# New orders of steps in the first attention block and in the recurrent block of a four-block kernel

## The chip, the cores and the metric

The kernel runs on one core of a Trainium2 chip. The metric is the device time of one execution in microseconds (us); less is better. Before the change the median of three runs is 4185.63 us. All arithmetic is in float32.

## What is computed

Four blocks follow each other on x (32 batches, 128 tokens, 512 channels), each with a context ctx of the same shape:

```python
x = L0(x, ctx)  # grouped-query cross attention, 32 heads of 16, 8 kv heads; residual; layer norm
x = L1(x, ctx)  # f = softmax(phi(ctx)^T theta(x)); y = f g(x); batch norm of Wz y; + x
x = L2(x, ctx)  # RWKV-like block: layer norm, token shift, five LoRA mixes, decay w,
                #   s = k v^T + w s over 128 tokens, group norm, gate, Wo; then a channel mix (Wfk, Wfr, Wfv)
x = L3(x, ctx)  # cross attention (16 heads of 32) and an MLP with gelu

# L0, the part that phase A computes together with most of L1
q = x @ Wq + bq; k = ctx @ Wk + bk; v = ctx @ Wv + bv
attn = softmax(q k^T * scale + mask)
out = (attn @ v) @ Wo + bo + x
x1 = layernorm(out) * gamma + beta
```

## The kernel before

The program has three phases. Phase A (`phase_a`, L141) computes L0 and the products of L1 up to Wz y; phase B (`phase_b`, L737) the batch norm's application, L2, and the keys and values of L3 for its idle slots; phase C (`phase_c`) L3. The change touches A and B only.

Each phase handles two batches (a pair) in one turn; there are 16 pairs. Every engine has its own queue of instructions and goes through the same table of steps in the same order. An engine skips a step at which it has nothing to do. In A the table is `SLOTS` (L153): a name and an offset. In turn i the step ("f0", -1) works on pair i-1, and ("k", 1) on pair i+1. Turns -1, 0, 1 and 14 to 17 are unrolled and leave out absent pairs; turns 2 to 13 run in a loop of two turns each. Semaphores make an engine wait for what it needs; an engine that waits holds up everything behind it on its own queue.

Steps of A, for n = 0 to 3 (two halves of the heads for each of two batches) and g = 0, 1 (the batch of the pair): xT and cT turn x and ctx; k, v, q0, q1 project; sc(n) computes scores into `pS`, DVE adds the mask and takes the maximum, POOL subtracts it; ta(n), tb(n) turn the scores (two banks each), ACT takes the exponential; pv(n) multiplies by v and by ones, DVE inverts and multiplies; o(g) projects with Wo, DVE adds it to `xl`, to which POOL's step xb(g) has added the bias, and takes statistics; n(g) normalises (POOL, DVE, POOL) and gives x1. th(g) projects x1 and ctx to theta, g and phi; f(g) computes the 512 x 512 scores of L1 into `pS`, with DVE's maximum and ACT's exponential; fr(g) inverts the sum; fs(g) scales on ACT; fTa(g), fTb(g) turn it (two banks each); y(g) and wy(g) are the last two products.

`pS` is one buffer of four banks: the next sc or f waits until the one before is read out. All other products go through the ring `pR` of four banks, in the order of the table; a product waits until the item four places before it has been read out. A step "...x" of B starts a product whose item stands at "...y" and so takes that bank early.

SP's queue is written out apart from the table. Its turn i is, in this order: store x1 of (pair i-1, g 0); load c and x of pair i+2 (waits for xT and cT of i+1); load the mask of i+1; 32 copies of k of pair i+1 into `kexp` (L318, waits for k); store cT; load xl0 and cl0 of pair i (L329, waits for that x1 store); store wy1 of pair i-2; store x1 of (i-1, 1); load xl1 and cl1; store wy0 of pair i-1 (L338).

```python
                if has(i):
                    load_late(i, 1)
                if has(i + -1):
                    store_wy(i + -1, 0)      # wait(out(j, "wy0")), then the store
```

In B a turn has 16 slots (`SLOTS_OF`, L760); each begins with one step of the scan over tokens: for each of the two batches six levels (score products on PE; DVE or ACT puts them into `A`; POOL scales `R` and `kT` for the next level), the product and the turned result. Behind it stand the slot's other steps, with a lag: "p" is the projection for pair i+1, "l" for pair i, "f" the finish of i-1, "e" of i-2. x2, stats, whiten, n1, shift make the normalised and shifted input; h and a0, a1 the LoRA mixes, sum3, sum2, m4 the sums on POOL; td, w the decay; k, r, v, g the projections; u, ut, own the current token's own term; gn_mean, gn_var, gn_div and gate the group norm; o, stats, whiten, n2, shift, fk, fr, fv the end of the block. A norm's reciprocal root of a variance is POOL's in the step stats, and ACT's square root in gn_var.

Of the kernel before, what the change touches and what calls it, by code (L numbers as in the profile page):

```python
# [80 lines left out]
class Ring:  # L81
# [29 lines left out]
    def out(self, turn, *name):  # L111

        n = self.at[name]
        return self.emptied[self.who[n]](turn, self.nth[n])
# [26 lines left out]
def phase_a(nc, dram, stats, kept):  # L141
# [7 lines left out]
    NR = 2 * G  # L149
# [1 line left out]


    SLOTS = [  # L153
# [5 lines left out]
    ]  # L159
    OFF = {s: off for slot in SLOTS for s, off in slot}  # L160
    ITEMS = {}
# [14 lines left out]
    with ExitStack() as ctx:  # L176
# [20 lines left out]
        xT, cT, kT = sb("xT", [P, KC, TOK]), sb("cT", [P, KC, TOK]), sb("kT", [P, TOK])  # L197
# [19 lines left out]
        loaded_w, loaded_rest, held = sig("loaded_w", 0), sig("loaded_rest", 0), sig("held", 0)  # L217
# [31 lines left out]
        def take(eng, j, *name):  # L249
            eng.wait_ge(*full(j, *name))  # L250
            return pR[:, ring.bank(*name), :]
# [155 lines left out]
        def _(pe):  # L407
            pe.wait_ge(loaded_w.sem, loaded_w.seen)

            def fill(j, *name, moved=()):  # L410

                for wait in ring.ready(when(j, name), name, moved):
                    pe.wait_ge(*wait)
                return pR[:, ring.bank(*name), :]
# [46 lines left out]
            def step(j, par, s):  # L461
                g = int(s[-1]) if s[-1].isdigit() else 0
# [21 lines left out]
                elif s == "v":  # L484
# [4 lines left out]
                            mm = nc.tensor.matmul(bank[:, g * P:g * P + P], cT[:, c, g * T:g * T + T], wv[:, c, :], start=(c == 0), stop=(c == KC - 1))  # L489
                    mm.then_inc(*ring.filled.up())  # L490
                elif s[0] == "q":
                    bank = fill(j, s, moved=[("xT", 1)])
                    for m in range(2):
                        at = (2 * g + m) * P
# [135 lines left out]
        def _(dve):  # L630
# [6 lines left out]
            def step(j, par, s):  # L637
                g = int(s[-1]) if s[-1].isdigit() else 0
                if s[:2] == "sc":
                    n = g  # L640
# [22 lines left out]
                elif s[:2] == "pv":  # L663
                    n, g = g, g // 2
                    if (j + -1).exists():
                        dve.wait_ge(*full(j + -1, "o%d" % g))
                    bank = take(dve, j, s)
                    nc.vector.reciprocal(rec[:, :], bank[:, 2 * T:4 * T]).then_inc(*den_inverted.up())  # L668
                    dve.wait_ge(*den_inverted(j, n + 1))
                    nc.vector.tensor_tensor(attT[g][:, 2 * (n % 2):2 * (n % 2) + 2, :], bank[:, 0:2 * T].rearrange("p (c t) -> p c t", c=2),  # L670
# [66 lines left out]
def phase_b(nc, dram, norm, kept):  # L737
# [18 lines left out]

    LAG = {"p": 1, "l": 0, "f": -1, "e": -2}
    SLOTS_OF = [
        [("e", "fv0"), ("p", "x2"), ("l", "v0x")],
        [("e", "fv1"), ("p", "stats")],  # L760
        [("l", "u"), ("l", "v0y"), ("l", "ut")],
        [("p", "whiten"), ("f", "gn_mean"), ("p", "n1"), ("l", "v1"), ("l", "g0x"), ("f", "gn_var"), ("p", "shift")],
        [("f", "gn_div"), ("l", "g0y"), ("l", "g1x"), ("l", "g1y"), ("f", "gate")],
        [("p", "h"), ("l", "own0"), ("p", "a0")],
        [],
        [("p", "a1")],
        [("f", "o0"), ("f", "o1")],
        [("p", "td"), ("p", "sum3"), ("p", "k0x"), ("f", "stats")],
        [("p", "sum2"), ("p", "w"), ("p", "k0y"), ("p", "k1x")],
        [("f", "whiten"), ("p", "k1y"), ("f", "n2")],  # L770
        [("p", "m4"), ("p", "r0"), ("l", "own1")],
        [("f", "shift"), ("p", "r1"), ("p", "first")],
        [("p", "uk"), ("f", "fk0")],
        [("f", "fk1"), ("f", "fr0"), ("f", "fr1")],
    ]

    def fills(kind, step):
# [1586 lines left out]
```

## Time and profile before

| | us |
|---|---|
| median of 3 runs | 4185.63 |
| lowest, highest | 4185.54, 4189.92 |
| profiled execution, its own time | 4189.92 |
| span of that execution | 4187.9 |
| PE busy | 3971.5 (95%) |
| DVE, ACT, POOL busy | 2254.8, 1503.1, 1405.5 |

In the span phase A takes 0 to about 1046 us, phase B to about 2813, phase C the rest. The profile is of one execution. A row of a timeline has the start, the length, the engine, the line, the operation, what is written and read, the number of instructions merged, and in brackets the idle time before it and what ended that. SPq is SP's queue: the time there is that of issuing a DMA and not of its data.

### The profile page before, as it was taken

What the parts mean: (1) busy time and instruction counts of PE and PEld (TensorE: products, weight loads), DVE (VectorE), ACT (ScalarE), POOL (GpSimd) and SP (SyncE); (2) the same over time, 40 slices, a digit from 0 to 9 for tenths busy, and PEclk for the clock granted to TensorE, in tenths of its full rate; (3) what the DMA queues carried; (4) which work ended last, traced back from release to release, by engine and by line L of the source; (5) the groups of instructions that cost most, each with busy time, mean ns of one, the idle gap of its engine ahead of it and who ended that gap; (6) DMA issues with size and microseconds to landing.
All of it is one profiled execution on the core that took longest, in us unless ns stands there. A gap on an engine that the chain in (4) does not pass through costs nothing. (4 is left out here: it accounts for less than half of the span.)

```text
span 4187.9 us, 78498 instructions
## 1 busy us (share of the span) xinstructions
PE 3971.5 (95%) x30176; PEld 2492.2 (60%) x30176; DVE 2254.8 (54%) x2705; ACT 1503.1 (36%) x2622; POOL 1405.5 (34%) x1178
## 2 busy tenths in 40 slices
PE   6999999997999999999999999978999999999998
PEld 5666666664666666666666667644544544545443
DVE  3666666664267777766777774325433434434430
ACT  2555555554234434444344433212222322312220
POOL 2333333342254555554554553103121211211210
PEclk8999999998999999999999999988999999999999
DMA  3221222211411001000110002132011010110100
GB/s 102 77 82 65 70 79 79 67 65 66 138 70 51 31 31 41 31 31 31 34 45 33 31 31 83 71 109 109 1 42 37 5 41 3 39 42 1 42 10 10
DMA packets 123637, 212.18 MB, mean 51 GB/s; under 512 B 19296, under 2 KB 39776, under 8 KB 121760
## 3 DMA queue, kind: packets, MB, share of 16 engines
q1 hardware_dynamic: 120736, 200.80, 13.9%
q8 instruction: 279, 4.57, 0.4%
q10 hardware_dynamic: 2560, 6.29, 0.4%
q14 instruction: 62, 0.51, 0.0%
HBM read 125.24 MB, written 67.11 MB: 46 GB/s over the span
## 5 line engine op out<-in xcount | busy, mean ns | idle before, releaser
L2118 PE MATMUL c_pR<-c_proj_w,c_fcT 128*128 128x512 f32 x1024 | 460.0, 597 | 7.2 <-PEq L1965 3.2
L2058 PE MATMUL c_pR<-s_Wfr,c_fc_w 128*128 128x512 f32 x1024 | 458.8, 598 | 5.7 <-ACTq L1965 1.9
L1661 DVE COPY_PREDICATED b_A<-b_mask,b_pS 128x2048 f32<-128x2048 uint32 x96 | 304.4, 3171 | 184.7 <-PE b_pS L1316 183.7
L718 POOL TENSOR_TENSOR a_S<-a_S,a_negmax 128x2048 f32<-128x2048 f32 x64 | 230.9, 3608 | 489.9 <-DVE a_negmax L652 489.9
L1814 POOL TENSOR_TENSOR b_R<-b_R,b_Wh 128x512 f32<-128x512 f32 x192 | 220.1, 1146 | 503.8 <-PE b_pS L1316 503.8
L2058 PEld LDWEIGHTS c_pR<-s_Wfr,c_fc_w 128*128 128x128 f32 x1024 | 191.9, 191 | 246.1 <-issue 241.4
L2118 PEld LDWEIGHTS c_pR<-c_proj_w,c_fcT 128*128 128x128 f32 x1024 | 189.2, 190 | 235.3 <-issue 224.1
L2128 ACT ACTIVATE c_fcT<-c_pR,s_vec 128x512 f32<-128x512 f32 x128 | 88.0, 688 | 609.7 <-PE c_pR L2058 580.9
L2229 DVE TENSOR_TENSOR c_res<-c_res,c_pR 128x512 f32<-128x512 f32 x128 | 88.0, 688 | 399.8 <-PE c_pR L2118 374.9
L2255 POOL TENSOR_TENSOR c_S<-c_S,c_negmax 128x1024 f32<-128x1024 f32 x64 | 121.3, 1895 | 524.3 <-DVE c_negmax L2201 524.3
L1316 PE MATMUL b_pS<-b_R,b_kT 32*128 32x128 f32 x6144 | 228.2, 285 | 42.1 <-POOL b_kT L1819 27.6
L1316 PEld LDWEIGHTS b_pS<-b_R,b_kT 32*128 32x128 f32 x6144 | 191.2, 187 | 127.0 <-issue 76.6
L1772 POOL TENSOR_TENSOR b_xm<-b_xm,b_xT 128x512 f32<-128x512 f32 x160 | 195.1, 1242 | 96.5 <-DVE b_xm L1617 73.8
L648 DVE SCALAR_TENSOR_TENSOR a_S<-a_pS,a_mask 128x2048 f32<-128x2048 f32 x64 | 146.3, 2285 | 144.3 <-PE a_pS L433 144.2
L1485 ACT ACTIVATE b_A<-b_pS 16x512 f32<-16x512 f32 (+2 forms) x224 | 199.8, 892 | 50.5 <-PE b_pS L1316 48.9
L566 ACT ACTIVATE a_probsT<-a_pR 128x512 f32<-128x512 f32 x256 | 138.1, 600 | 201.9 <-PE a_pR L442 201.5
L2209 DVE RECIPROCAL c_rec<-c_pR 128x256 f32<-128x256 f32 x64 | 112.4, 1757 | 158.2 <-PE c_pR L2103 153.9
L668 DVE RECIPROCAL a_rec<-a_pR 128x256 f32<-128x256 f32 x64 | 112.5, 1757 | 121.3 <-PE a_pR L457 116.4
L2240 POOL TENSOR_TENSOR c_rstd<-c_veps,c_half 128x1 f32<-128x1 f32 x64 | 41.0, 641 | 378.5 <-DVE c_veps L2168 378.5
L442 PEld LDWEIGHTS a_pR<-a_ident,a_S 128*128 128x128 f32 x1024 | 116.1, 144 | 58.5 <-issue 57.8
L652 DVE TENSOR_REDUCE a_negmax<-a_S 128x16 f32<-128x2048 f32 x64 | 146.3, 2286 | 2.2
L442 PE MATMUL a_pR<-a_ident,a_S 128*128 128x128 f32 x1024 | 137.0, 280 | 5.4 <-ACT a_probsT L566 3.0
(262 smaller groups left out, 7843.7 us busy)
## 6 DMA issues: line engine op xcount, KB each, us to landing
a_c<-ctx SPq DMA_DIRECT2D x16, 512.0 KB, 4.0
a_x<-x SPq DMA_DIRECT2D x16, 512.0 KB, 5.0
a_kexp<-a_kT SPq DMA_DIRECT2D x512, 16.0 KB, 1.8
mid_cT<-a_cT SPq DMA_DIRECT2D x16, 512.0 KB, 2.6
a_xl<-x SPq DMA_DIRECT2D x32, 256.0 KB, 2.7
a_cl<-ctx SPq DMA_DIRECT2D x32, 256.0 KB, 3.1
mid_x<-a_xl SPq DMA_DIRECT2D x32, 256.0 KB, 3.0
mid_wy<-a_wy SPq DMA_DIRECT2D x32, 256.0 KB, 2.1
```

Of the source, the lines that this page charges most:

```text
L442: mm = nc.tensor.transpose(bank[:, i * T:i * T + T], S[n % 2][:, 8 * (s[1] == "b") + 4 * b + i, :], ident[:, :])
L566: nc.scalar.activation(probsT[n % 2][:, at:at + 4, :], bank.rearrange("p (h t) -> p h t", h=4), ACT.Exp).then_inc(*emptied["act"].up())
L648: nc.vector.scalar_tensor_tensor(out=S[n % 2][:, :, :], in0=pS[:, :, :].rearrange("p r (h t) -> p (r h) t", t=T), scalar=float(HD) ** -0.5 ...
L652: nc.vector.tensor_reduce(negmax[n % 2][:, :], S[n % 2][:, :, :], AX.X, ALU.max, negate=True).then_inc(*max_found.up())
L718: nc.gpsimd.tensor_tensor(S[n % 2][:, :, :], S[n % 2][:, :, :], negmax[n % 2][:, :].unsqueeze(2).to_broadcast([P, RH, T]), ALU.add)\
L1316: mm = nc.tensor.matmul(pS[:, r, c * P:c * P + P].rearrange("p (e n h) -> p e n h", e=2, h=h), kT[par][at, c, g * T:g * T + T], later, sta ...
L1485: ins = nc.scalar.activation(A[rows, :, 2 * h * b + h:2 * h * b + 2 * h], pS[rows, :, :].rearrange("p r (q t) -> p (r q) t", t=T // 2)[:, ...
L1661: nc.vector.copy_predicated(A[:, :, :].rearrange("p q (n two h) -> p q n two h", two=2, h=h)[:, :, :, 1, :], masks[h][:, :].bitcast(U32).r ...
L1772: nc.gpsimd.tensor_tensor(part, part, xT[0][:, 2 * h:2 * h + 2, :, 1:T + 1].rearrange("p k g t -> p (k g) t"), ALU.add)\
L1814: nc.gpsimd.tensor_tensor(later, later, decay, ALU.mult).then_inc(*r_moved.up())
L2058: mm = nc.tensor.matmul(bank, w[:, c, at * P:at * P + P], src[:, c, :], start=(c == 0), stop=(c == KC - 1))
L2118: mm = nc.tensor.matmul(bank, fcT[part % 2][:, m, g * T:g * T + T], proj_w[:, KC * part + m, :], start=(m == 0), stop=(m == KC - 1))
```

## The change

Phase A has a new table. Several offsets differ: ta3, tb3 go from -1 to 0, fs1 from -2 to -1, xb1 from -1 to 0, wy0 from -1 to -2. Two waits are added: PE's q0 waits for the weights, as v did, and DVE's reciprocal in pv waits for the multiply of the pv before. Phase B has a new assignment of steps to the sixteen slots, with other orders within them; all lags are kept. SP's code is not touched, nor is any instruction that computes.

```diff
     SLOTS = [
-        [("sc0", 0), ("ta3", -1), ("cT", 1), ("tb3", -1), ("k", 1), ("fs1", -2), ("pv3", -1), ("th0", -1), ("xT", 1), ("fTa1", -2), ("fTb1", -2),
-         ("xb1", -1)],
-        [("sc1", 0), ("o1", -1), ("ta0", 0), ("y1", -2), ("tb0", 0), ("f0", -1), ("v", 1), ("n1", -1), ("pv0", 0), ("fr0", -1), ("wy1", -2)],
-        [("sc2", 0), ("ta1", 0), ("tb1", 0), ("q0", 1), ("fs0", -1), ("pv1", 0), ("th1", -1), ("fTa0", -1), ("fTb0", -1), ("xb0", 0)],
-        [("sc3", 0), ("o0", 0), ("ta2", 0), ("y0", -1), ("tb2", 0), ("f1", -1), ("q1", 1), ("n0", 0), ("pv2", 0), ("fr1", -1), ("wy0", -1)],
+        [("sc0", 0), ("fTa1", -2), ("fTb1", -2), ("cT", 1), ("pv3", -1), ("th0", -1), ("sc1", 0), ("k", 1), ("xT", 1)],
+        [("ta0", 0)],
+        [("tb0", 0), ("f0", -1), ("o1", -1), ("q0", 1), ("y1", -2), ("n1", -1), ("fr0", -1), ("sc2", 0), ("wy0", -2), ("ta1", 0), ("tb1", 0), ("fs0", -1), ("pv0", 0), ("pv1", 0), ("v", 1), ("th1", -1), ("fTa0", -1), ("sc3", 0), ("ta2", 0), ("fTb0", -1), ("wy1", -2), ("xb0", 0), ("tb2", 0), ("xb1", 0), ("f1", -1), ("fr1", -1), ("y0", -1), ("fs1", -1), ("pv2", 0), ("o0", 0), ("ta3", 0), ("n0", 0), ("tb3", 0)],
+        [("q1", 1)],
     ]
...
+                    if g == 0:
+                        pe.wait_ge(loaded_rest.sem, loaded_rest.seen)
...
+                    if n or (j + -1).exists():
+                        dve.wait_ge(*(out(j, "pv%d" % (n - 1)) if n else out(j + -1, "pv%d" % (NR - 1))))
...
     SLOTS_OF = [
-        [("e", "fv0"), ("p", "x2"), ("l", "v0x")],
-        [("e", "fv1"), ("p", "stats")],
-        [("l", "u"), ("l", "v0y"), ("l", "ut")],
-        [("p", "whiten"), ("f", "gn_mean"), ("p", "n1"), ("l", "v1"), ("l", "g0x"), ("f", "gn_var"), ("p", "shift")],
-        [("f", "gn_div"), ("l", "g0y"), ("l", "g1x"), ("l", "g1y"), ("f", "gate")],
-        [("p", "h"), ("l", "own0"), ("p", "a0")],
+        [("p", "x2"), ("e", "fv0"), ("l", "v0x")],
+        [("e", "fv1")],
+        [("l", "u"), ("l", "v0y"), ("p", "stats"), ("l", "ut")],
+        [("l", "g0x"), ("p", "whiten"), ("p", "n1"), ("f", "gn_mean"), ("f", "gn_var"), ("l", "v1")],
+        [("f", "gn_div"), ("p", "shift"), ("l", "g0y"), ("l", "g1x"), ("l", "g1y"), ("f", "gate")],
+        [("p", "h"), ("p", "a0"), ("l", "own0")],
         [],
         [("p", "a1")],
-        [("f", "o0"), ("f", "o1")],
-        [("p", "td"), ("p", "sum3"), ("p", "k0x"), ("f", "stats")],
-        [("p", "sum2"), ("p", "w"), ("p", "k0y"), ("p", "k1x")],
-        [("f", "whiten"), ("p", "k1y"), ("f", "n2")],
-        [("p", "m4"), ("p", "r0"), ("l", "own1")],
-        [("f", "shift"), ("p", "r1"), ("p", "first")],
+        [("f", "o0"), ("f", "o1"), ("p", "sum3")],
+        [("p", "td"), ("p", "k0x")],
+        [("p", "w"), ("f", "stats"), ("p", "k0y")],
+        [("f", "whiten"), ("l", "own1"), ("p", "k1x"), ("p", "k1y"), ("f", "n2"), ("p", "sum2")],
+        [("p", "m4"), ("p", "r0"), ("f", "shift")],
+        [("p", "r1"), ("p", "first")],
         [("p", "uk"), ("f", "fk0")],
-        [("f", "fk1"), ("f", "fr0"), ("f", "fr1")],
+        [("f", "fr0"), ("f", "fk1"), ("f", "fr1")],
     ]
```

## Rows read from the trace of the kernel before

**Rows 1.** The page: PE's busy time, and PE and its clock in 40 slices

```profile
PE 3971.5 (95%) x30176; PEld 2492.2 (60%) x30176; DVE 2254.8 (54%) x2705; ACT 1503.1 (36%) x2622; POOL 1405.5 (34%) x1178
...
PEclk8999999998999999999999999988999999999999
```

**Rows 2.** Windows of 100 us: length, busy PE, PEld, DVE, ACT, POOL, clock, DMA

```profile
200.00:300.00 100.00, 96.80 (x960) 66.40 (x959) 62.49 (x61) 53.47 (x111) 38.88 (x22) 1.00 0.20 66
...
1500.00:1600.00 100.00, 96.07 (x923) 68.57 (x915) 71.35 (x95) 43.12 (x75) 53.40 (x54) 1.00 0.10 33
```

**Rows 3.** Timeline of PE in phase A, turns 2, 7, 8 and 15

```profile
150.00 1.15 PE L433 MATMUL a_pS<-a_kexp,a_qT 32*128 32x256 f32 x16
...
448.59 1.15 PE L433 MATMUL a_pS<-a_kexp,a_qT 32*128 32x256 f32 x16
...
491.33 3.70 PE L502 MATMUL a_pR<-a_wo,a_attT 128*128 128x512 f32 x8
...
506.18 1.12 PE L547 MATMUL a_pR<-a_yT,a_wzT 128*128 128x512 f32 x2
510.04 1.15 PE L433 MATMUL a_pS<-a_kexp,a_qT 32*128 32x256 f32 x16 [2.73 <-issue]
...
929.71 1.15 PE L433 MATMUL a_pS<-a_kexp,a_qT 32*128 32x256 f32 x16
```

**Rows 4.** Timeline of SP's queue in phase A, the same turn

```profile
460.43 0.41 SPq L300 DMA_DIRECT2D a_c<-ctx  x1
...
462.53 21.41 SPq L318 DMA_DIRECT2D a_kexp<-a_kT  x32
...
485.26 0.36 SPq L329 DMA_DIRECT2D a_xl<-x  x1
...
508.18 0.36 SPq L338 DMA_DIRECT2D mid_wy<-a_wy  x1
```

**Rows 5.** Timeline of POOL and DVE in phase A: bias add, residual add

```profile
467.46 0.68 DVE L675 TENSOR_TENSOR a_xl<-a_pR,a_xl 128x512 f32<-128x512 f32 x1
488.08 1.28 POOL L722 TENSOR_TENSOR a_xl<-a_xl,a_rows 128x512 f32<-128x512 f32 x1 [0.89 <-DMA a_xl<-x]
```

**Rows 6.** Timeline of PE behind idle times of 5 us, and warm

```profile
1009.32 2.05 PE L507 MATMUL a_pR<-a_xl,a_wthT 128*128 128x512 f32 x2 [5.27 <-PEq L281]
...
1594.18 3.72 PE L1199 MATMUL b_pR<-b_z,s_Wfk 128*128 128x256 f32 x16
...
2790.18 9.50 PE L1199 MATMUL b_pR<-b_z,s_Wfk 128*128 128x256 f32 x32 [5.01 <-DVE b_z L1575]
```

**Rows 7.** Timeline of PE in one turn of phase B: scans

```profile
1514.84 1.19 PE L1316 MATMUL b_pS<-b_R,b_kT 32*128 32x128 f32 x32
...
1531.98 1.17 PE L1316 MATMUL b_pS<-b_R,b_kT 32*128 32x128 f32 x32 [1.85 <-POOL b_kT L1819]
...
1556.13 0.66 PE L1333 MATMUL b_pS<-s_ident,b_oT 128*128 128x128 f32 x4 [0.72 <-ACT b_oT L1490]
...
1558.92 1.19 PE L1316 MATMUL b_pS<-b_R,b_kT 32*128 32x128 f32 x32 [0.84 <-POOL b_R L1814]
```

**Rows 8.** Timeline of DVE and ACT in the same turn

```profile
1538.85 1.23 DVE L1569 TENSOR_TENSOR b_sx<-b_xT 128x1024 f32<-128x1024 f32 x1 [0.61 <-ACT b_xT L1394]
...
1549.78 1.76 DVE L1640 TENSOR_TENSOR b_o<-b_v_pad,b_usum 128x512 f32<-128x512 f32 x1
...
1574.95 2.88 DVE L1562 TENSOR_SCALAR b_xn<-b_x,b_mv,b_rstd 128x512 f32<-128x512 f32 x2
...
1541.13 0.26 ACT L1502 ACTIVATE b_grstd<-b_gsum 128x64 f32<-128x64 f32 x1
```

**Rows 9.** Timelines of PE and SP: sc0 of turn 1; copies; kept tiles

```profile
92.73 1.15 PE L433 MATMUL a_pS<-a_kexp,a_qT 32*128 32x256 f32 x16 [0.47 <-issue]
...
57.58 22.11 SPq L318 DMA_DIRECT2D a_kexp<-a_kT  x32
...
988.72 2.03 SPq L350 DMA_DIRECT2D s_Wfr<-L_xattn_v_w  x1
```

## The prediction

> **What bounds the kernel now.** I read the page first: TensorE is busy 95% of the span and its granted clock is at full speed nearly everywhere [rows 1]. The windows then show that this holds within each of the two blocks that the change touches: of 100 us PE has matmuls in 97 in phase A and in 96 in phase B, while DVE, ACT and POOL stay at 39 to 74 [rows 2]. So only PE's idle time can be won, and a new order wins or loses by the waits that it puts ahead of PE. In the timeline of PE, an A turn between sc0 at 448.59 and the next at 510.04 is idle for 2.73 us once in two turns (the jump back of the loop), and for 0.3 us ahead of sc2, which waits for the exponential of f0 [rows 3]. From sc0 of turn 2 at 150.00 to sc0 of turn 15 at 929.71 there are 13 turns of 59.98 us; about 58.3 of a turn is PE work. In B a turn (scan 0 at 1514.84 to the next, 93.7 us) is idle for 1.85 ahead of scan 3, 0.72 ahead of the turned scan and 0.84 ahead of scan 8 [rows 7]; with 0.4 elsewhere that is 3.8, and the window leaves 3.9 in 100 [rows 2]. The most that the change can win in steady state is thus 13 x 1.7 = 22 us in A and about 15 x 3.8 = 57 us in B. The queue of SP is the other view to read: its order is not changed by the diff, but what it waits for is.
>
> **A, the move that costs.** The table gives wy0 an offset of -2 in place of -1. SP's turn i still ends with the store of wy0 of pair i-1. Before, that step stood at the end of PE's turn i (PE 506.18, store 508.18) [rows 3, 4]; now it is executed in PE's turn i+1, just after sc2, and SP waits there with everything of its own turn i+1 behind it: the store of x1, the loads of c and x, the mask, 32 copies of k into kexp, the store of cT, and only then the load of xl0. Call the start of wy0 on PE W.
> 1. W to the store's issue on SP: 508.18 - 506.18 = 2.0 [rows 3, 4].
> 2. The store, the x1 store and four waits to the load of c: an estimate of 1.4, from issues of 0.35 to 0.4 each [rows 4].
> 3. Load of c (460.43) to load of xl0 (485.26): 24.8, of which the 32 copies take 21.4 on SP's queue [rows 4]. This is issue time; their data land behind it.
> 4. Issue of xl0 (485.26) to the bias add of POOL that waited for it (488.08): 2.8 [rows 4, 5]; the add 1.3; DVE's add of o0 0.7, and 0.6 for three hand-overs [rows 5]. Sum 33.6 after W.
>
> Who waits for o0 being taken out of PSUM? The ring has four banks, and in the new order o0, ta3 (two), tb3 (two) follow each other: the second half of tb3 needs o0's bank. PE's own work from W up to there is wy0, ta1, tb1, pv0, pv1, v, th1, fTa0, sc3, ta2, fTb0, wy1, tb2, f1, y0, pv2, o0, ta3 and half of tb3: by start-to-start times of the same steps in the turn of rows 3 (its first and last of some 38 rows stand there) 1.05 + 1.8 + 3.8 + 2.0 + 2.7 + 0.9 + 1.1 + 0.95 + 0.9 + 1.05 + 1.0 + 1.9 + 1.9 + 1.9 + 3.5 + 0.95 + 0.5 = 27.9. PE is idle for 33.6 - 27.9 = 5.7 us. Behind tb3's second half stand q1, sc0, fTa1, fTb1, cT, pv3, th0, sc1, k, xT, ta0, tb0, f0, o1, q0, y1 and sc2 up to the next W, 30.2 us by the same rows. So this is a closed cycle of 33.6 + 30.2 = 63.8 us, through SP's queue, and no other engine's slack shortens it. Before, the load of xl0 was issued 36.7 us behind sc0 (485.26 against 448.59) and the bias add was done 5.7 us ahead of o0's end (489.4 against 495.0) [rows 3 to 5]; now it is issued 26.3 + 28.2 = 54.5 behind sc0. That 6 us of cover is gone.
>
> An idle time of this length also lowers the clock. After 5.27 us idle at 1009.32 the theta matmul takes 2.05 where two such matmuls took 1.12, at 506.18, and that and the next ten steps' worth cost about 3.6 us; after 5.01 at 2790.18 the same 32 matmuls take 9.50 whose first 16 took 3.72 warm, at 1594.18: some 2.2 us more [rows 6]. This stretch at 1.2 GHz lies on the cycle. Ends: 0 (as after the 1.85 of rows 7) and 3.6; I take 2.8, near the mean of the two rows with an idle time like this one. Turn: 63.8 + 2.8 = 66.6.
>
> How often: SP's turns 2 to 14 have both the late wait and the 32 copies, 13 cycles. 13 x (66.6 - 59.98) = +86 us; without the clock +50, with 3.6 and half a microsecond for loops' jumps +103. The 2.7 us jump of the loop and the 0.3 ahead of sc2 vanish inside the new wait and are already in the 59.98.
>
> **A, the rest.** The other moves without the SP cycle: pv2's bank is needed by the first half of tb3 and q1 needs ta3's, and ACT has f1's exponentials, fs1 (2.6) and then ta3 in its queue, so PE would wait about 1.3 us there; that takes back what sc2 and the jump give. The added wait on the multiply of the pv before (DVE, on its own result) and the added wait of q0 for weights loaded in the first 20 us cost nothing beyond 0.1 us each: DVE is idle for a third of the turn, behind the wait stand only its own next steps. Filling: ta3 and tb3 move into their own turn, and turn 0 can end at some 85 us instead of 92.73 [rows 9], since k's copies, on SP's queue from 57.6 in the trace of before, have landed by 82; -9 us (0 to -12). Draining: o1 no longer has the reduction of f0 between its statistics and n1, and f1 no longer stands behind y0; th1 comes about 8 us sooner behind the last turn, half of it given back by a cold PE; with ta3 and tb3 gone -9 us (-3 to -14). The load of the kept tiles (all issued by 988.72 + 2.03 [rows 9]) starts some 15 us later, but the last wy of the drain isn't stored before 1043, so it stays covered. Phase A in all: +86 - 18 = +68, from +24 to +100.
>
> **B.** stats moves behind scan 2's copy on DVE, so that copy starts about 1.9 us sooner and scan 3 goes at once: -1.9, of which g0x gives back 0.7, since its bank is that of ut's second half and usum is not out sooner. shift, though, moves behind gn_div. Before, DVE did it (1538.85, then four mixes, 4.1 us) while it waited for ACT's square root [rows 8]; now DVE is idle there for 1.8 us and shift ends about 5 later than before: 1547.7, if scan 0 is at 1514.84. g0's gate product comes behind it and frees the bank that h needs: h starts at about 1548.5, not at the 1546.8 that PE could: +1.6. own0 (three operations, the first at 1549.78, 3.1 us) moves behind a0, so the add of the turned scan comes at 1559.3 and scan 8 at about 1560.1 where it was 1558.92 [rows 7, 8]; the 0.84 us of idle becomes 1.3. First half +1.2. Second half: whiten and n2 move up against own1 and m4's two; n2 then waits 0.4 for whiten, taken at the 2.88 us that its two operations took beside POOL's sum at 1574.95 [rows 8]. No step of rows 7 shows an idle time there before; now about 0.5. Sum +1.7 a turn, and since in the turns at the ends fewer finishing steps are there, 14 of them: +22 us. SP's order in B is untouched, and the steps on which its loads wait (x2, w, fv) keep their places within 2 us. Bounds: -1.5 a turn (scan 3's gain alone stays) and +3: -21 to +42.
>
> **Sum.** Against the profiled execution (4189.92, its span 4187.9 and 2.0 around it): +68 + 22 = +90. The median of the three runs is 4.3 lower than that execution, so the forecast for the median is 4185.6 + 90 = 4276 us.
>
> **Rivals.** (1) The load of xl0 isn't late after all: SP runs ahead, or the copies are issued faster when no other engine works beside them. It decides at 28 us from W to o0's freeing, so the 32 copies would have to take 16 us or less. Against it: they take 21.4 us at 462.53 and 22.1 in turn 0 [rows 4, 9], 512 of them in 16 turns with hardly a spread. Then A is 13 x (58.3 + 1.3 - 59.98) - 18 = -23, and with B 4185. With B's lower bound this is the faster side: -23 - 21 = -44, 4142 us. The Trainium skill (DMA: Bandwidth & Descriptors, section "Rules for kernel authors") says to issue early and wait late, as the fixed setup cost then overlaps; by that rule the late load costs nothing here, and it would give this rival's time. The rows speak for the fixed part (2.8) being hidden, not for the 24.8 of queue ahead of it.
> (2) The cycle is there but PE keeps its clock: +50 - 18 + 22 = +54, 4240.
> (3) B wins what the trace has to give, all of its 3.8 us a turn, and A is as forecast: +68 - 53 = +15, 4201. For it: DVE is idle for a quarter of the turn; against it: shift behind gn_div.
> (4) The cycle turns longer, because DVE's jump of the loop falls between n0 and sc0 and pv3's bank is freed late for k: 1.5 us a turn more, +110, 4296.
>
> **Chances.** Forecast with A near 66.6: 0.45; (1) 0.14; (2) 0.14; (3) 0.09; (4) 0.18. Range: from (3) and (2)'s lower part to (4) with B's upper bound, 4195 to 4320. A measurement of this kernel can tell some 0.2%, 8.4 us, from no change. Faster by more than that: most of (1), 0.11; within: 0.08; slower: 0.81.
>
> **What would show it.** Right: in A, SP's load of c comes 3 to 4 us behind ACT's evacuation of wy0; xl0 is issued some 54 us behind sc0; PE shows one idle time of 5 to 6 us a turn in the middle of tb3, with matmuls of double length behind it; turns of 64 to 68 us. In B: an idle time of 1 to 2 us ahead of h, none ahead of scan 3, 1.3 ahead of scan 8, a turn of 95 to 96 us. Wrong: A turns under 61 us or POOL's xb0 not waiting for DMA; B turns under 93 us.

## The result and the profile after

| | us |
|---|---|
| before, beside it: median of 4 runs | 4185.59 |
| after: median of 4 runs (lowest, highest) | 4248.35 (4244.63, 4250.58) |
| ratio, 95% interval | 1.0146 (1.013 to 1.0162) |
| profiled execution of after, its own time and span | 4250.19, 4248.5 |

The change makes the kernel 1.5% slower, by 62.8 us. The forecast was 4276, with a range from 4195 to 4320. The time lies in the range, but 28 us under the forecast, and that difference is made of errors with opposite signs. Cutting both timelines of PE at the first matmul of phase B and the first of phase C gives, in us:

| | before | after | difference | forecast |
|---|---|---|---|---|
| phase A, to B's first matmul | 1052.0 | 1118.4 | +66.4 | +68 |
| phase B, to C's first matmul | 1775.2 | 1758.9 | -16.3 | +22 |
| phase C | 1360.7 | 1371.2 | +10.5 | 0 |

The page of after: PE's busy time and clock, which answer to [rows 1], and two groups: one of the MLP's products in phase C, and the scores' transposes of phase A (with the idle time ahead of them).

```profile
PE 3962.9 (93%) x30176; PEld 2499.9 (59%) x30176; DVE 2268.2 (53%) x2705; ACT 1495.3 (35%) x2622; POOL 1422.8 (33%) x1178
...
PEclk9999999999899999999999999998999999999999
...
L2061 PE MATMUL c_pR<-s_Wfr,c_fc_w 128*128 128x512 f32 x1024 | 459.8, 599 | 14.9 <-issue 10.8
...
L441 PE MATMUL a_pR<-a_ident,a_S 128*128 128x128 f32 x1024 | 135.0, 282 | 91.3 <-DVE a_xl L678 89.9
```

PE's busy time hardly differs; the loss is idle time. 89.9 us of it stand in one group, ta/tb, put down to DVE's add of o. The page's clock in tenths of the whole span does not show what the window of 100 us in phase A does, beside [rows 2]: PE falls from 96.80 to 89.58 busy and the granted clock from 1.00 to 0.92.

```profile
200.00:300.00 100.00, 89.58 (x784) 63.85 (x786) 57.26 (x55) 44.67 (x93) 37.35 (x21) 0.92 0.18 60
```

The cycle in turn 7 of phase A. PE's timeline, then that of SP's queue, of POOL and of DVE; they answer to [rows 3 to 5].

```profile
477.47 1.15 PE L432 MATMUL a_pS<-a_kexp,a_qT 32*128 32x256 f32 x16
...
503.58 1.13 PE L548 MATMUL a_pR<-a_yT,a_wzT 128*128 128x512 f32 x2
...
529.40 1.47 PE L441 MATMUL a_pR<-a_ident,a_S 128*128 128x128 f32 x12
536.43 1.12 PE L441 MATMUL a_pR<-a_ident,a_S 128*128 128x128 f32 x4 [5.56 <-DVE a_xl L678]
537.34 5.49 PE L497 MATMUL a_pR<-a_xT,a_wq 128*128 128x256 f32 x16
542.76 1.15 PE L432 MATMUL a_pS<-a_kexp,a_qT 32*128 32x256 f32 x16
```

```profile
505.58 0.36 SPq L337 DMA_DIRECT2D mid_wy<-a_wy  x1
506.18 0.35 SPq L333 DMA_DIRECT2D mid_x<-a_xl  x1
507.00 0.41 SPq L299 DMA_DIRECT2D a_c<-ctx  x1
...
509.12 21.05 SPq L317 DMA_DIRECT2D a_kexp<-a_kT  x32
...
531.48 0.36 SPq L328 DMA_DIRECT2D a_xl<-x  x1
```

```profile
534.30 1.26 POOL L725 TENSOR_TENSOR a_xl<-a_xl,a_rows 128x512 f32<-128x512 f32 x1 [9.30 <-DMA a_xl<-x]
```

```profile
535.68 0.69 DVE L678 TENSOR_TENSOR a_xl<-a_pR,a_xl 128x512 f32<-128x512 f32 x1 [5.91 <-POOL a_xl L725]
```

Read them as one chain: wy0 at 503.58, its store 2.0 behind it, the load of c 1.4 behind that, the load of xl0 24.5 later, POOL's add 2.8 later, DVE's add, and PE's tb3 again at 536.43. That is 32.9 us where the prediction added up 33.6; this turn is the shortest of the 13, and their mean is 34.2. xl0 is issued 54.0 us behind sc0 (54.5 forecast, 36.7 before). The same wait stands in each of the 13 turns, between 5.56 and 8.06 us long (6.9 on average), and q1 behind it takes 4.55 to 5.94 (5.4 on average) where 3.62 is its time at full speed. From sc0 of turn 2 (142.82) to sc0 of turn 15 (1007.38) a turn takes 66.50 us on average; 66.6 was forecast. Filling took 7 us less than before and draining 11 less.

In phase B the timeline of PE in a turn, from scan 3 to scan 8, answers to [rows 7], and DVE's row of the finish's whiten to [rows 8]:

```profile
1501.00 1.17 PE L1319 MATMUL b_pS<-b_R,b_kT 32*128 32x128 f32 x32
1502.65 1.99 PE L1202 MATMUL b_pR<-b_xm,s_Wg 128*128 128x256 f32 x8 [0.48 <-ACT b_usum L1467]
1505.46 1.09 PE L1224 MATMUL b_pR<-s_ident,b_xn 128*128 128x128 f32 x8 [0.81 <-DVE b_xn L1565]
...
1517.27 1.17 PE L1319 MATMUL b_pS<-b_R,b_kT 32*128 32x128 f32 x32
1518.37 1.99 PE L1242 MATMUL b_pR<-b_xn,b_w 128*128 128x256 f32 x8
...
1529.47 1.19 PE L1319 MATMUL b_pS<-b_R,b_kT 32*128 32x128 f32 x32 [0.78 <-POOL b_R L1817]
```

```profile
1548.10 1.98 DVE L1565 TENSOR_SCALAR b_xn<-b_x,b_mv,b_rstd 128x512 f32<-128x512 f32 x2 [0.89 <-POOL b_rstd L1761]
```

The scan at 1501.00 is scan 3; it does not wait, g0x waits 0.48 behind it and n1 0.81. h at 1518.37, for which 1.6 us of waiting were forecast, does not wait. A turn is 93.28 us on average (11 turns). Before, the eleven scans 8 from 1465.15 to 2410.02 are 94.49 apart on average: some turns take 93.8, others 95.2. In the longer ones the clock falls behind the wait of scan 3. The timeline of before, in such a turn:

```profile
1907.10 1.81 PE L1316 MATMUL b_pS<-b_R,b_kT 32*128 32x128 f32 x32 [1.84 <-POOL b_kT L1819]
1908.84 1.97 PE L1221 MATMUL b_pR<-s_ident,b_xn 128*128 128x128 f32 x8
```

The same two took 1.17 and 1.09 at full speed.

### The profile page after: what moved, and what is told of

It is laid out like the page before. It is cut to its first block and busy times, and to the rows that moved or that the text cites. A ratio compares the mean times of both kernels' runs of the same rounds, so it can differ in the third digit from the quotient of the medians.

```text
span 4248.5 us, 78581 instructions
## 1 busy us (share of the span) xinstructions
PE 3962.9 (93%) x30176; PEld 2499.9 (59%) x30176; DVE 2268.2 (53%) x2705; ACT 1495.3 (35%) x2622; POOL 1422.8 (33%) x1178
## 5 line engine op out<-in xcount | busy, mean ns | idle before, releaser
L1817 POOL TENSOR_TENSOR b_R<-b_R,b_Wh 128x512 f32<-128x512 f32 x192 | 239.5, 1247 | 490.4 <-PE b_pS L1319 489.1
L1319 PE MATMUL b_pS<-b_R,b_kT 32*128 32x128 f32 x6144 | 226.9, 284 | 17.1 <-POOL b_R L1817 10.5
L1775 POOL TENSOR_TENSOR b_xm<-b_xm,b_xT 128x512 f32<-128x512 f32 x160 | 208.1, 1322 | 84.1 <-DVE b_xm L1620 58.3
L441 PE MATMUL a_pR<-a_ident,a_S 128*128 128x128 f32 x1024 | 135.0, 282 | 91.3 <-DVE a_xl L678 89.9
L497 PE MATMUL a_pR<-a_xT,a_wq 128*128 128x256 f32 x512 | 140.3, 436 | 6.0 <-DMA a_vec<-vecs 3.1
```

The source lines that it names most:

```text
L441: mm = nc.tensor.transpose(bank[:, i * T:i * T + T], S[n % 2][:, 8 * (s[1] == "b") + 4 * b + i, :], ident[:, :])
L497: mm = nc.tensor.matmul(bank[:, m * TOK:m * TOK + TOK], wq[:, c, at:at + P], xT[:, c, :], start=(c == 0), stop=(c == KC - 1))
L1319: mm = nc.tensor.matmul(pS[:, r, c * P:c * P + P].rearrange("p (e n h) -> p e n h", e=2, h=h), kT[par][at, c, g * T:g * T + T], later, sta ...
L1775: nc.gpsimd.tensor_tensor(part, part, xT[0][:, 2 * h:2 * h + 2, :, 1:T + 1].rearrange("p k g t -> p (k g) t"), ALU.add)\
L1817: nc.gpsimd.tensor_tensor(later, later, decay, ALU.mult).then_inc(*r_moved.up())
```

## The experiments

For each kernel: its median and its ratio to executions of before taken beside it (medians 4184.8 to 4187.5), and from its profiled execution the mean turn of A (sc0 of turn 2 to 15) and of B (scans 8), and the lengths of the phases. The old phase A, the same code in seven profiles, ends between 1048.5 and 1058.8 us. Its end goes with the clock behind the jump of its loop: sc0 takes 2.09 us there instead of 1.15 at one of five jumps in the four profiles that end at 1048.5 to 1053.0, at three in the one that ends at 1053.8, and at four in those that end at 1056.2 and 1058.8. Phase C, apart from the two lengths told below, repeats within 2.2 us, and the old phase B, whose turns are of two lengths, within 6.5. So a reason in B is judged by B's turn first.

| kernel | median | ratio (95%) | A turn | A | B turn | B | C |
|---|---|---|---|---|---|---|---|
| before (profile) | 4185.6 | | 59.98 | 1052.0 | 94.49 | 1775.2 | 1360.7 |
| after | 4248.4 | 1.0146 (1.013 to 1.0162) | 66.50 | 1118.4 | 93.28 | 1758.9 | 1371.2 |
| store moved | 4137.2 | 0.9879 (0.9862 to 0.9896) | 57.79 | 1002.6 | 93.27 | 1761.5 | 1371.8 |
| load ahead | 4265.7 | 1.0178 (1.0156 to 1.0199) | 67.26 | 1140.1 | | 1760.7 | 1369.6 |
| load ahead, xb1 last | 4152.3 | 0.9926 (0.9908 to 0.9945) | 58.77 | 1017.7 | | 1760.7 | 1369.6 |
| before + wy0 alone | 4392.3 | 1.0488 (1.0465 to 1.0511) | 75.46 | 1252.6 | | 1774.1 | 1361.1 |
| A alone | 4267.8 | 1.0193 (1.0176 to 1.021) | 66.45 | 1116.1 | 94.67 | 1779.0 | 1370.7 |
| B alone | 4174.3 | 0.9967 (0.9955 to 0.998) | 60.56 | 1056.2 | 93.27 | 1761.7 | 1360.7 |
| B: stats alone | 4232.2 | 1.0114 (1.0097 to 1.0131) | | 1053.0 | 97.27 | 1819.6 | 1361.4 |
| B: stats, g0x | 4197.3 | 1.0024 (1.0014 to 1.0034) | | 1048.5 | 94.94 | 1783.1 | 1360.0 |
| B: stats, g0x, shift | 4194.7 | 1.0023 (1.0013 to 1.0032) | | 1049.0 | 94.81 | 1782.3 | 1360.9 |
| B alone, shift back | 4188.1 | 1.0007 (0.9997 to 1.0018) | | 1058.8 | 94.48 | 1775.6 | 1360.0 |
| before + 15 in C | 4196.5 | 1.0032 (1.0019 to 1.0045) | | 1053.8 | | 1772.5 | 1371.5 |
| store moved + 49 in C | 4126.0 | 0.9853 (0.9836 to 0.9869) | 57.79 | 1003.8 | 93.30 | 1760.7 | 1358.0 |

### The cycle through SP's queue

**Store moved.** The kernel after, with one line of SP's program elsewhere:

```diff
                 if has(i):
                     load_late(i, 0)
                 if has(i + -2):
+                    store_wy(i + -2, 0)
                     store_wy(i + -2, 1)
...
-                if has(i + -1):
-                    store_wy(i + -1, 0)
...
-                wait(wy_stored[0](N - 2, 16))
+                wait(wy_stored[0](N - 3, 16))
```

> The kernel after with one step of SP's queue moved: the store of wy0 is that of pair i-2 and stands beside the store of wy1 of pair i-2, behind the load of xl0, instead of at the end of the turn for pair i-1 (and the kept tiles' load waits for one store fewer). Theory (the closed cycle through SP's queue): SP now reaches the 32 copies as soon as k is there, xl0 is issued about 36 us behind sc0 instead of 54, the idle time in the middle of tb3 goes, and with it the matmuls of double length behind it. A turn of phase A falls from 66.5 to 59.0 to 60.0 us; 13 turns x 6.9 = -90, so about 4158 us, from 4150 to 4172. Rival (the new table itself holds PE up, by ACT's or DVE's queue, and SP is only late because PE is): tb3 still waits, the time stays above 4230 us.

4137.2 us, below the 4150 to 4172 expected. The wait in tb3 is gone. SP's queue in turn 7, and the one wait ahead of sc0 that is left in two turns, on PE's timeline (sc0 of that turn is at 429.26):

```profile
444.19 21.68 SPq L317 DMA_DIRECT2D a_kexp<-a_kT  x32
...
467.20 0.36 SPq L328 DMA_DIRECT2D a_xl<-x  x1
```

```profile
487.76 1.15 PE L431 MATMUL a_pS<-a_kexp,a_qT 32*128 32x256 f32 x16 [1.22 <-ACT a_qT L589]
```

xl0 goes out 37.9 us behind sc0. A turn takes 57.79, less than I had allowed (59 to 60): the new table alone, without the cycle, is 2.2 us a turn better than the old one, whose loop jump of 2.73 us [rows 3] no longer shows. The change as made hides a gain under its loss.

**Before with wy0 alone.**

```diff
-        [("sc2", 0), ("ta1", 0), ...
+        [("sc2", 0), ("wy0", -2), ("ta1", 0), ...
-        ... ("fr1", -1), ("wy0", -1)],
+        ... ("fr1", -1)],
```

> The kernel before with one entry of phase A's table changed: wy0 leaves the end of the turn and stands behind sc2 of the next turn with the offset -2; everything else as before. Theory: the same cycle through SP's queue, and longer, since in the old table o0's bank is asked for earlier (by the first half of tb2, some 20 us of PE's work behind wy0 instead of 28). 33.6 us of chain plus 38.3 of PE's work from tb2 to the next wy0 = 71.9, and some 3 us for the clock behind 13 us of idle: 75 a turn, 13 x 15 = +195, about 4380 us, from 4330 to 4420; PE's idle time stands ahead of tb2 and is put down to DVE's add of o0. Rival (the loss comes from the new order on ACT and DVE): within 15 us of 4186.

4392.3 us and 75.46 a turn, for 75 expected. The wait stands where it was said, on PE's timeline:

```profile
436.18 1.97 PE L442 MATMUL a_pR<-a_ident,a_S 128*128 128x128 f32 x8 [13.60 <-DVE a_xl L675]
```

One entry of a table, no instruction more, costs 4.9%. The new order of the other steps isn't needed for the loss; it softens it, since it asks for o0's bank later.

**Load ahead.** The kernel after, with the load in front of what was queued ahead of it; the late wait stays.

```diff
+                if has(i):
+                    load_late(i, 0)
                 if has(i + 1):
                     load_mask(i + 1, 1 - par)
                     spread_k(i + 1, 1 - par)
                     store_cT(i + 1)
-                if has(i):
-                    load_late(i, 0)
```

> The kernel after with the load of xl0 and cl0 issued ahead of the mask and of the 32 copies; SP's late wait for wy0 stays. Theory: the late wait alone costs nothing, it is the 22 us of issuing queued between it and the load that do. The load is issued about 6.5 us behind wy0's start (with the wait for the x1 store's landing) and the bias add is done at some 11, far ahead of the 28 at which tb3 asks for it. The copies end later, about 31 us behind wy0's start, where the next sc0 stands at 32: at most 1 us of idle ahead of sc0. A turn of 59 to 61 us, 4150 to 4185 us in all, likeliest 4162. Rival (any wait of SP for a step of the next turn costs the turn, whatever lies behind it): 4230 us or more.

4265.7 us: slower than after. My expectation failed, and the time is one that its rival allowed (4230 or more). tb3 does not wait any more, but th0 does, by 5.5 us, and sc0 by 1.6 for the last copy. PE's timeline, then POOL's:

```profile
472.46 1.15 PE L432 MATMUL a_pS<-a_kexp,a_qT 32*128 32x256 f32 x16 [1.59 <-DMA a_kexp<-a_kT]
...
483.78 2.07 PE L508 MATMUL a_pR<-a_xl,a_wthT 128*128 128x512 f32 x2 [5.52 <-POOL a_xl L732]
```

```profile
478.61 1.26 POOL L725 TENSOR_TENSOR a_xl<-a_xl,a_rows 128x512 f32<-128x512 f32 x1 [16.27 <-DMA a_xl<-x]
479.83 0.55 POOL L728 TENSOR_TENSOR a_rstd<-a_veps,a_half 128x1 f32<-128x1 f32 x1
```

POOL sits for 16.27 us in xb1, for the load of xl1, which still stands behind the copies, and n0 of the other batch is queued behind it. I had followed only the first consumer of the late queue. What I left out was the second load and the order on POOL.

**Load ahead, and xb1 behind n0.** In the kernel above:

```diff
-... ("tb2", 0), ("xb1", 0), ("f1", -1), ... ("n0", 0), ("tb3", 0)]
+... ("tb2", 0), ("f1", -1), ... ("n0", 0), ("xb1", 0), ("tb3", 0)]
```

> The kernel with the load of xl0 ahead of the copies, and in phase A's table the step xb1 moved behind n0 (it was ahead of it). Theory (with xl0 early the late wait for wy0 delays xl1 instead, whose load stands behind the copies; POOL waits for it in xb1 with n0 behind it on its queue, so x1 and th0 come late: 44.1 us from wy0 to th0 and 23.3 from there to the next wy0 make the 67.3 of a turn): with xb1 behind n0, POOL's wait holds up nothing that PE needs soon, the 6 us ahead of th0 go, and what is left is the wait of sc0 for the last copy: 32.8 us from wy0 to sc0 and 26.1 from sc0 to wy0, 58.9 a turn against 57.8 in the kernel whose store was moved (4137). 4137 + 13 x 1.1 = 4152 us, from 4142 to 4175. Rival (the wait for a step of the next turn finds another victim of the same size): 4230 or more.

4152.3 us, 58.77 a turn, for 4152 and 58.9 expected. So both halves are shown: the late wait costs a turn only through what is queued behind it on SP and who waits for that, twice over; the rival (any late wait costs the turn) is out.

The Trainium skill (DMA: Bandwidth & Descriptors, section "Rules for kernel authors") advises to issue a DMA early and to wait for it late. The prediction read it as if a late load cost nothing. But the load itself was issued late here, 54.0 us behind sc0 instead of 36.7. The runs agree with the rule as it stands: with xl0 issued at 37.9, in the kernel with the store moved, a turn takes 57.79 us for 66.50. SP's wait for wy0 served nobody who was in a hurry, but it blocked 24.5 us of issuing behind it.

### Phase B

**B alone.** The kernel before with all of B's new slots.

> The kernel before with the new slots of phase B alone. Theory (B's gain is its own: a turn of 93.3 us instead of 93.8 and 95.2 in turn, because the 1.85 us of idle ahead of scan 3 and the low clock behind them are gone): phase B is 16 us shorter, 4170 us, and if the 10 us that phase C lost in the profile of after belong to B's change, 4180. Rival (the 16 us only moved over from phase A's later end, whose transfers B's start no longer waits for): 4186 and turns of 94.5 on average.

4174.3 us; phase B takes 1761.7 us (-13.5) and a turn 93.27. The gain is B's own. **A alone**, the counterpart (the new table of A with the old slots of B):

> The kernel after with phase B's old slots: phase A's new table alone. Theory (the two blocks add up, and phase C's loss goes with A's table, since that one lengthens TensorE's queue by 15 instructions): 4248.4 + 13 to 16 for phase B's gain = 4263 us, from 4256 to 4270, that is +66 from phase A and +10.5 from phase C against the kernel before; phase C 1371 us. Rival (A's later end or its kept tiles' load interacts with B): outside of that range.

4267.8 us. The parts add up: phase A 1116.1, B 1779.0, C 1370.7.

**B, stats alone.**

```diff
-        [("e", "fv1"), ("p", "stats")],
-        [("l", "u"), ("l", "v0y"), ("l", "ut")],
+        [("e", "fv1")],
+        [("l", "u"), ("l", "v0y"), ("p", "stats"), ("l", "ut")],
```

> The kernel before with one step of phase B moved: stats of the projection part stands behind v0y in slot 2 instead of in slot 1; everything else as before. Theory (what B won is the wait ahead of scan 3 and the low clock behind it): the 1.85 us ahead of scan 3 are gone, g0x gives back 0.7, and the turns in which scan 3 and n1 ran at the lower clock (95.2 instead of 93.8 us, about half of them) are gone too. A turn falls from 94.65 on average to about 92.9 us; 15 of them are -26, so 4160 us against 4186, from 4155 to 4172; that is more than the whole new order of phase B gave (4174). Rival (the gain needs the other moves, of own, shift and sum2): 4180 or more.

4232.2 us, 1.1% slower; expected was 4160. Scan 3 no longer waits, but n1, which stands right behind it in the old slot 3, does; PE's timeline:

```profile
1543.54 1.17 PE L1316 MATMUL b_pS<-b_R,b_kT 32*128 32x128 f32 x32
1548.00 1.97 PE L1221 MATMUL b_pR<-s_ident,b_xn 128*128 128x128 f32 x8 [3.29 <-DVE b_xn L1562]
```

The statistics had been late for scan 3 and in time for n1; now it is the other way round and the idle time is longer, 3.29 for 1.85, with a cold clock in every turn (1.97 for 1.09).

**Two moves, then three.** g0x to the front of slot 3, then shift behind gn_div as well:

```diff
-        [("p", "whiten"), ("f", "gn_mean"), ("p", "n1"), ("l", "v1"), ("l", "g0x"), ("f", "gn_var"), ("p", "shift")],
-        [("f", "gn_div"), ("l", "g0y"), ...
+        [("l", "g0x"), ("p", "whiten"), ("f", "gn_mean"), ("p", "n1"), ("l", "v1"), ("f", "gn_var")],
+        [("f", "gn_div"), ("p", "shift"), ("l", "g0y"), ...
```

> The kernel before with two moves in phase B: stats behind v0y in slot 2, and g0x to the front of slot 3, ahead of whiten and n1. Theory (the first move alone made n1 wait 3.3 us for whiten, since n1 stood right behind scan 3; g0x fills 1.8 of these and waits 0.5 itself): waits of 0.5 ahead of g0x, 0.8 to 1.0 ahead of n1 and, as shift still stands ahead of gn_div, 1.05 ahead of the transposes of the gate: a turn of 94.5 us, that of the kernel before (94.5 on average), so 4180 to 4190 us, likeliest 4186. Rival (these two moves are all of phase B's gain): turns of 93.3, 4172.

> The same, and a third move: shift behind gn_div. The edits of own, sum2, sum3, x2, the finish's stats and shift and m4's neighbours stay as in the kernel before. Theory (the three moves together are phase B's gain, the rest of its new order is worth nothing): the gate's transposes no longer wait, a turn of 93.3 us as with all of the new slots, 4172 us, from 4166 to 4178. Rival (own's move behind a0 has a part in it): turns of 94 or more, 4182.

With two moves n1 waits 0.8 as expected, but the transposes of the group norm's result wait 1.44, not 1.05: a turn of 94.94 and 4197.3 us, 11 more than expected. With three, that wait goes, but PE waits 1.06 ahead of h: 94.81 and 4194.7, where 4172 was expected. So something outside the three moves is part of the gain. On PE, 1.49 of the 1.54 us between this turn and the one of 93.27 stand between n1 and a0 of the first half (17.77 us against 16.28), so the moves in the second half (sum2, sum3 and the rest) have no part in them. PE's, DVE's and ACT's timeline of the kernel with three moves show more:

```profile
1454.01 1.99 PE L1239 MATMUL b_pR<-b_xn,b_w 128*128 128x256 f32 x8 [1.06 <-DVE b_gT L1626]
```

```profile
1447.69 0.55 DVE L1685 RECIPROCAL b_grstd<-b_grstd 128x64 f32<-128x64 f32 x1 [3.18 <-ACT b_grstd L1502]
```

```profile
1441.97 1.06 ACT L1499 ACTIVATE b_z<-b_o 128x1024 f32<-128x1024 f32 x1 [2.95 <-DVE b_o L1675]
...
1443.15 1.93 ACT L1394 ACTIVATE b_xT<-b_pR,s_vec 128x256 f32<-128x256 f32 x4
1444.96 0.61 ACT L1444 ACTIVATE b_v_pad<-b_pR 128x512 f32<-128x512 f32 x1
1445.60 0.47 ACTq L1447 DMA_DIRECT2D b_v_last<-b_v_pad  x1
1446.10 1.28 ACT L1502 ACT_TABLE_LOAD   x1 [0.53 <-ACT b_v_pad L1444]
1447.40 0.26 ACT L1502 ACTIVATE b_grstd<-b_gsum 128x64 f32<-128x64 f32 x1
```

DVE has nothing to do for 3.18 us because ACT comes late to the square root. Two things stand ahead of it on ACT's queue. ACT waits 2.95 us for DVE's part of gn_mean (`b_z<-b_o`) and takes n1 out of PSUM (`b_xT`) only behind that; then it takes v1 out of PSUM (`b_v_pad`) and issues a DMA before it loads the table. In the kernel after, n1 stands ahead of gn_mean and gn_var ahead of v1. ACT's timeline there, then DVE's:

```profile
1506.15 1.93 ACT L1397 ACTIVATE b_xT<-b_pR,s_vec 128x256 f32<-128x256 f32 x4 [1.04 <-PE b_pR L1224]
1507.96 1.06 ACT L1502 ACTIVATE b_z<-b_o 128x1024 f32<-128x1024 f32 x1
1509.05 1.28 ACT L1505 ACT_TABLE_LOAD   x1
1510.54 0.26 ACT L1505 ACTIVATE b_grstd<-b_gsum 128x64 f32<-128x64 f32 x1 [0.21 <-DVE b_gsum L1684]
1510.70 0.58 ACT L1447 ACTIVATE b_v_pad<-b_pR 128x512 f32<-128x512 f32 x1
```

```profile
1510.83 0.55 DVE L1688 RECIPROCAL b_grstd<-b_grstd 128x64 f32<-128x64 f32 x1 [0.32 <-ACT b_grstd L1505]
```

The table is loaded while DVE still sums, and DVE waits 0.32. Of the 2.86 us between the two waits of DVE, v1 holds ACT for 1.0 in the kernel with three moves (1445.08, where n1's evacuation ends, to 1446.10); the rest goes with gn_mean ahead of n1. That these two exchanges in slot 3 make up the 1.54 us a turn is read from these rows. Neither was run by itself, so how the gain divides between them is not shown.

**B alone, shift back** ahead of gn_div, at the end of slot 3:

> The kernel before with phase B's new slots, in which shift goes back to its old place ahead of gn_div, where DVE waits for ACT's square root. Theory (shift's place decides how long its mixes take, since POOL works beside them at the old place and not at the new one, and h has slack for both): the four mixes take 2.8 us again instead of 1.7, no wait ahead of h in either kernel, the time within 6 us of the kernel with the new slots, 4168 to 4180 us. Rival (shift behind gn_div costs h 1.2 us a turn, as the prediction had it, and another edit hides it): 18 us faster than that kernel, 4156.

A turn of 94.48 against 93.27, so shift's new place wins 1.2 us a turn, where the theory gave it nothing. The total, 4188.1, also lies above the expected 4168 to 4180, which neither side had. The length of the mixes was as expected, though: DVE's timeline with shift back, and POOL's beside it:

```profile
1454.66 2.71 DVE L1575 SCALAR_TENSOR_TENSOR b_xn<-b_sx,s_vec,b_xT 128x256 f32<-128x256 f32 x4
```

```profile
1454.10 1.44 POOL L1814 TENSOR_TENSOR b_R<-b_R,b_Wh 128x512 f32<-128x512 f32 x1 [6.16 <-PE b_pS L1316]
1455.50 0.80 POOL L1819 TENSOR_TENSOR b_kT<-b_kT,b_Wh 128x256 f32<-128x256 f32 x1
```

and POOL's, then DVE's, with all new slots:

```profile
1449.77 1.05 POOL L1814 TENSOR_TENSOR b_R<-b_R,b_Wh 128x512 f32<-128x512 f32 x1 [6.16 <-PE b_pS L1316]
```

```profile
1449.90 1.00 DVE L1687 TENSOR_TENSOR b_z<-b_grstd 128x64 f32<-128x64 f32 x1
...
1454.39 1.67 DVE L1575 SCALAR_TENSOR_TENSOR b_xn<-b_sx,s_vec,b_xT 128x256 f32<-128x256 f32 x4
```

The four mixes take 2.71 while POOL scales R and kT, and 1.67 when it rests; then the small product of gn_div falls beside POOL and takes 1.00 for 0.22. With shift back, the transposes of the group norm's result wait 0.95 to 1.05 us on PE; with shift behind gn_div they don't, and that is most of the 1.2. The Trainium skill (SBUF — State Buffer, section "SBUF: two separate sides") tells of one port pair that DVE, in an operation with two inputs in SBUF, and GpSimd (POOL) share by an exclusive lock, so that the one that starts later waits. The 1.04 and 0.78 us that move with POOL's work agree: the small product ends at 1450.90, just behind POOL's operation at 1450.82.

### Phase C, whose code is the same

Without added instructions, C takes 1360 to 1361.4 us in all kernels with A's old table and 1369.6 to 1371.8 in those with the new one. The new table makes TensorE's queue 15 instructions longer before C (skipped steps of the unrolled turns), counted in the two programs: C's loop begins at instruction 6502 instead of 6487. **Before + 15 in C**, and **store moved + 49 in C**, each with:

```diff
+            for _ in range(15):        # 49 in the other
+                pe.sem_inc(pad.sem, 1)
             run(pe, step, skipped(pe, None))
```

> The kernel before with 15 instructions added to TensorE's queue at the start of phase C: increments of a semaphore that nobody waits for. They shift phase C's loop on TensorE to the place that it has in the kernel after (instruction 6502 of its queue instead of 6487); no other engine and no other phase changes. Theory (the 10.5 us that phase C lost though its code is the same come from where its loop lies, and show as 1.3 to 2.3 us of idle time put down to issue, once in a pass of 165 us): phase C takes 1371 us instead of 1360.7, 4196 us in all. Rival (they come from something that phases A or B leave behind, or from another engine's queue): phase C at 1361, 4186.

> The kernel after with the store of wy0 moved on SP's queue (4137 us) and 49 increments of a semaphore that nobody waits for, added to TensorE's queue at the start of phase C. Its loop then begins at instruction 6551 of the queue, 64 behind where it begins in the kernel before (6487). Theory (phase C's 10.5 us hang on the place of its loop in the queue, and that place counts modulo 64 instructions): phase C takes 1361 us instead of 1371.8, and the whole 4127, from 4122 to 4131. Rival (it isn't modulo 64, or the lower place itself is what helps): phase C stays at 1370 to 1373, 4137 us.

C at 1371.5 and the whole at 4196.5 with 15, as expected; C at 1358.0 and the whole at 4126.0 with 49, where 1361 and 4127 were expected. In the groups of before, of before + 15 and of store moved + 49, the idle time ahead of the MLP's product:

```profile
L2058 PE MATMUL c_pR<-s_Wfr,c_fc_w 128*128 128x512 f32 x1024 | 458.8, 598 | 5.7 <-ACTq L1965 1.9 <-issue 1.3 <-DVEq L1965 0.9
```

```profile
L2058 PE MATMUL c_pR<-s_Wfr,c_fc_w 128*128 128x512 f32 x1024 | 459.7, 598 | 15.6 <-issue 11.3 <-ACTq L1965 1.9 <-DVEq L1965 0.9
```

```profile
L2060 PE MATMUL c_pR<-s_Wfr,c_fc_w 128*128 128x512 f32 x1024 | 456.0, 596 | 4.8 <-ACTq L1967 1.9 <-DVEq L1967 0.9 <-ACT s_Wfr L2132 0.9
```

That the place of the loop in the queue decides is shown. That it counts modulo 64 fits the two runs and isn't settled by them: 6484 (before with wy0 alone), 6487 and 6551 are good starts and 6502 is a bad one.

The kernel with the store moved and 49 instructions more is the fastest of all, 1.5% faster than before (interval 0.9836 to 0.9869).

## Why the prediction was right or wrong

1. **SP waits for wy0 and carries xl0 with it.** Right in mechanism and near in size: from wy0 to tb3's second half 34.2 us on average of the 13 turns (32.9 in the one shown) for 33.6, a turn of 66.50 for 66.6; shown by taking the wait away (57.79) and by making it alone (75.46).
2. **The cold clock on the cycle, 2.8 us a turn.** q1 takes 0.9 to 2.3 more than at full speed, 1.8 on average, and the four transposes ahead of it some 0.4 more. So this term was 0.6 too large, and the idle time, 5.7 for 6.9, was 1.2 too small. PE's own work around the cycle was taken some 0.7 too long. That the turn comes out within 0.1 us is in part luck.
3. **Without the cycle the new table wins next to nothing** (turns of 59.6 in rival 1). Wrong: it wins 2.2 us a turn. The forecast did not depend on it. Rival 1's turn would have been 1.8 us too long, 24 us over the 13 turns.
4. **Filling and draining, -9 each.** Measured -7 and -11, so the sum of -18 was right.
5. **B: scan 3's wait goes, g0x gives back 0.7.** Right as to place, and right in sum by luck. The 1.85 us are gone, but 0.5 come back ahead of g0x and 0.8 ahead of n1, which I had left out: 0.6 won, for 1.2. The rest is the clock: behind the 1.85 us it fell in seven of the 13 turns, 1.4 us each time, 0.75 on average. I had read [rows 7] in a turn in which it had not fallen and took 0 for it.
6. **B: shift behind gn_div makes h wait 1.6, and the second half 0.5.** This is the step that failed, and it gave B the wrong sign. I took the time of ACT's square root from [rows 8], where it stands behind v1, and overlooked that the same line of the diff puts gn_var ahead of v1 and n1 ahead of gn_mean. With both left as they were (three moves), PE does wait ahead of h, by 1.06 us in the turn shown. With the whole new order h does not wait, and shift's move wins 1.2 a turn, because the transposes of the group norm's result no longer wait. Nor does n2 wait for whiten in the second half: its two operations took 1.98 us, not the 2.88 of [rows 8].
7. **B: own0 behind a0 costs 0.46 at scan 8.** The three operations of own take 2.0 us instead of 3.1, with hardly any POOL work beside them now, and scan 8 waits 0.78 to 0.95 against 0.84. Worth nothing either way.
8. **C unchanged.** Wrong by 10.5 us; the position of its loop in TensorE's queue was not in the sum.

Three figures of the prediction's text do not come out as written. The first half's terms (-1.9, +0.7, +1.6 and 0.46 for scan 8) add up to 0.9, where 1.2 was taken from scan 8's start. 14 turns of 1.7 are 24, not 22. The highest share in [rows 2] is 71, not 74. None of them is what turned the sign of B.

In all B was 38 us too high, A 2 too high and C 10.5 too low, which makes 29 in the profiled executions and 28 in the medians. So the total came nearer to the measured one than B's part did, because C's loss, which was not in the sum, took up some of B's error.

## What to carry to other kernels

When a step moves to a later turn, look first at queues written out apart from the table that wait for it: list what is issued behind that wait, and for each of these its first consumer and what is queued behind that consumer on its own engine. The moves of B were not worth something each: stats alone cost 1.1%, with g0x and shift beside it 0.2%, and the whole new order won 0.3%. So work out the arrival on every engine in the new order before sizing one wait with the old rows. And time a phase that was not touched as well: it may lie elsewhere in the queue.

## What was not expected of the hardware

- A loop of TensorE with the same instructions takes 11 to 14 us longer over phase C (1371.5 against 1360.7, 1371.8 against 1358.0) for beginning at another place in the engine's queue. It shows as idle time of 1.0 to 1.9 us put down to issue, about once in 165 us, right behind the first four matmuls of an MLP product.
- An idle time of 1.84 us lowered the clock in some turns and not in others of the same loop (scan 3 at 1.81 or 1.17 us); one of 3.29 us did so in the turns read. In the same way the idle time of 2.2 to 2.8 us at the jump of the old phase A's loop lowered the clock at one to four of its five jumps, from profile to profile. Why it falls in one turn and not in the next stays open. Whether that jump hangs on the place of its loop in the queue was not tried either.
